# A 5x5 convolution moved from split 128-column matmuls to plain float32 on two tiles of 64 columns

## The chip, the cores and the metric

The kernel runs on one core of a Trainium2 chip. The metric is the time on the device in microseconds (us), median of three runs. TensorE multiplies, VectorE (DVE), ScalarE (ACT) and GpSimd (POOL) work on the on-chip memory, SBUF; TensorE's results land in PSUM; SP only issues DMAs. An instruction waits on semaphores, and each engine takes its instructions in the order of its program.

## The reference

```python
# B, C, H, W = 16, 256, 64, 64; DIM = 8; HEADS = 32
qkv = jnp.einsum('bchw,oc->bohw', x, w_qkv)                     # 768 channels
dw = conv(qkv, w_dw, 5x5, padding 2, one group per channel)
agg = einsum('bgihw,goi->bgohw', dw by groups of 8, w_pw)       # 96 groups of 8 channels
qkv_ms = jnp.concatenate([qkv, agg], axis=1)                    # 64 heads of q, k, v
q = relu(t[:, :, :8]); k = relu(t[:, :, 8:16]); v = t[:, :, 16:] plus a row of ones
vk = jnp.einsum('bhen,bhdn->bhed', v, k)
out = jnp.einsum('bhed,bhdn->bhen', vk, q)
out = out[:, :, :-1] / (out[:, :, -1:] + EPS)
y = jnp.einsum('bchw,oc->bohw', out, w_proj)                    # then batch norm
return x + y
```

All of it is float32.

## The kernel before

A product that must be as exact as float32 is done here by *splitting*: a matrix is stored as hi (rounded) and lo (the rest), and three matmuls of the faster type F32R add up hi x hi, lo x hi and hi x lo (`split_passes`).

**Part 0** (`phase0_weights`) prepares weights. The depthwise 5x5 and the pointwise 8x8 are multiplied into one 5x5 kernel of 8 by 8 channels for each of the 96 groups, laid into zeros of 11x11 and stored in DRAM (`kern_d`).

**Part 1** (`phase1_qkv`), for each of 16 images and each half of 128 channels: qkv by split matmuls (L582) into 24 banks of PSUM, 8 each for q, k, v. A ring of three banks is read in turn, even banks by ScalarE (L429), odd ones by VectorE (L506), into a stage tile that holds the picture as a *grid*: the 64x64 pixels sorted by their place in a patch of 4x4, 16 planes of 17x17 values, shifted by two. VectorE makes relu(q) (L515) from the stage of q. SP stores each stage tile (`grid_d`) and relu(q) (`q_d`). Then k and v are transposed in 18 units (L593) and vk is summed (L606, matmuls on 32 columns).

**Part 2** (`phase2_agg`) is the convolution. It runs over 32 heads; a head has 24 slots (parts k, v, q by 8 pairs of images). In a slot the input is 8 channels by 16 planes, 128 partitions, of two images; the output is 8 channels by 16 planes again. A patch of 4x4 outputs needs inputs of 2x2 patches, so there are four quadrants, each three split matmuls: 12 matmuls of 128x128 by 512 values (L985). Before them ScalarE makes grid_hi (L907), two displaced copies at once, and GpSimd and VectorE make grid_lo (L794, L816). VectorE builds the weights, *bands*, from windows of the stored kernels (L825, split at L833 and L835); a window is eight DMAs a part, each of which reads the kernel 16 times with a displacement (L732). SP loads grids (L771), one DMA for four images, in a ring of three. ScalarE reads the result (L915 for k and v, L920 for q). Slots 2 to 17 are followed by four transposes (L994) of what the slot two before left, slots 13, 15, 17 and 19 also by vk (L1009, 32 plain float32 matmuls on tiles of 32 columns). The transposes are read by ScalarE and VectorE in turn (L940, L848: even and odd units). ScalarE issues the store of relu(q) (L926) behind the read of the next slot.

**Part 3** (`phase3_out`) works on chunks of 512 pixels in the order of the planes: denominators (`dens`, L1396, plain float32 on four tiles of 32 columns), their inverses spread over the channels (L1408), q times them (L1294), the split projection (L1425), and VectorE's addition to x in the order of the picture (L1304):

```python
v = xy[par][:, kt, :].rearrange("p (by yo bx xo) -> p yo xo by bx", yo=PATCH, by=NB, bx=NB)
v = v[:, yo, xo:xo + 2]
nc.vector.tensor_tensor(v, ps_y[kt][:].rearrange("p (a b c) -> p a b c", a=2, b=NB), v,
                        ALU.add).then_inc(s_f, 1)
```

The order of every engine's work is written out by hand in its block; nothing schedules it.

Of the kernel before, what the change touches and what calls it, by code (L numbers as in the profile page):

```python
# [26 lines left out]
F32 = mybir.dt.float32  # L27
# [5 lines left out]
P = 128  # L33
C = 256
# [9 lines left out]
GS = NB + 1  # L44
GRID = GS * GS
STG = NPL * GRID
# [3 lines left out]
RWIN = KROW - 3 * PADK - 3  # L50
# [208 lines left out]
def phase1_qkv(nc, keep, x_d, grid_d, q_d, n_batch):  # L259
# [13 lines left out]
    assert NHB % RING == 0 and UNITS % GROUP == 0 and STG - UNITS * 2 * P <= GS  # L273
    with ExitStack() as ctx:
# [4 lines left out]
        stage = [m.sb(f"stage_{'qkv'[j]}", [P, NPL, GS, GS]) for j in range(PARTS)]  # L279
# [27 lines left out]
        s_qst = m.sem("relu_q_stored")  # L307
        LOADS = 16 * KT

# [6 lines left out]
        def placed(j, yo, xo, rows):  # L316

            yi, xi = (yo + 2) % PATCH, (xo + 2) % PATCH
            y0, x0 = int(yo >= 2) + rows.start, int(xo >= 2)
            return stage[j][:, yi * PATCH + xi:yi * PATCH + xi + 2, y0:y0 + rows.stop - rows.start, x0:x0 + NB]  # L320

        def placements(j, bank):

            yo, first = bank // 2, bank % 2 * (NB // 2)
            made = conv_bank(j, bank)[:].rearrange("p (by bx xo) -> p xo by bx", bx=NB, xo=PATCH)
            for xo in (0, 2):
                yield placed(j, yo, xo, slice(first, first + NB // 2)), made[:, xo:xo + 2]
# [19 lines left out]
        def unit_tile(j, u, t):  # L347

            at = (2 * u + t) * P
            return stage[j][:].rearrange("p a b c -> p (a b c)")[:, at:at + P]  # L350
# [6 lines left out]
        with nc.Block() as block:  # L357
            @block.sync
            def _(sp):
                def stores(b):  # L360
                    for half in range(KT):
                        hb = (b, half)
                        for j in range(PARTS):
# [6 lines left out]
                            sp.dma_start(grid_d[b, row:row + P, :],  # L370
                                         stage[j][:].rearrange("p a b c -> p (a b c)")).then_inc(s_st[j], 16)
# [6 lines left out]
                for j in range(PARTS):  # L378
                    sp.sem_inc(s_st[j], 16)
# [9 lines left out]
                for j in range(PARTS):  # L389
                    sp.wait_ge(s_st[j], 16 * (KT * n_batch + 1))  # L390
                sp.wait_ge(s_qst, 16 * (KT * n_batch + 1))

            @block.scalar
            def _(act):
# [18 lines left out]
                def body(b, last):  # L413
                    for half in range(KT):
                        hb = (b, half)
                        split = half == KT - 1 and not last
                        for j in range(PARTS):

                            act.wait_ge(s_zero, j + 1)
                            act.wait_ge(s_st[j], upto(hb, 16) + 16)  # L420
# [29 lines left out]
            def _(pool):  # L450
# [31 lines left out]
                for j in range(PARTS):  # L482
                    set_weights(0, j)
                    nc.gpsimd.memset(stage[j][:].rearrange("p a b c -> p (a b c)"), 0.0).then_inc(s_zero, 1)
# [6 lines left out]
            def _(dve):  # L491
# [17 lines left out]
                def relu_q(hb, yo):  # L509
# [3 lines left out]
                    for xo in (0, 2):  # L513
                        at = PATCH * yo + xo
                        nc.vector.tensor_scalar_max(qbuf[:, at:at + 2, :].rearrange("p a (b c) -> p a b c", c=NB),  # L515
                                                    placed(0, yo, xo, slice(0, NB)), 0.0).then_inc(s_q, 1)
# [12 lines left out]
                def body(b, last):  # L529
                    for half in range(KT):  # L530
                        hb = (b, half)
                        for j in range(PARTS):

                            dve.wait_ge(s_zero, j + 1)
                            dve.wait_ge(s_st[j], upto(hb, 16) + 16)
# [134 lines left out]
def phase2_agg(nc, keep, kern_d, grid_d, q_d, n_batch, n_heads):  # L670
# [8 lines left out]
    G32 = 4 * DIM  # L679
    VRING = 4  # L680
# [5 lines left out]
    RING = 3  # L686
    PART = (1, 2, 0)
    PRODUCT = [NPAIR + 5 + 2 * j for j in range(JOINT)]
    COLLECT = [s + 1 for s in PRODUCT]
    assert n_batch % CH == 0 and SLOTS % RING == 0 and CHUNKS % RING == 0  # L690
    with ExitStack() as ctx:
        m = Mem(nc, ctx)
        xin = [m.sb(f"grid_in{i}", [P, CH, GS, GS]) for i in range(RING)]
        gh = [m.sb(f"grid_hi{i}", [P, 2, 2 * GS, NB], F32R) for i in range(RING)]
        gl = [m.sb(f"grid_lo{i}", [P, 2, 2 * GS, NB], F32R) for i in range(RING)]
        win = [m.sb(f"window{jj}", [P, KROW]) for jj in range(PARTS)]
        bh = [m.sb(f"band_hi{jj}", [P, 4, DIM, PATCH, PATCH], F32R) for jj in range(PARTS)]
# [809 lines left out]
```

## Time and profile before

| | us |
|---|---|
| median of three runs (lowest, highest) | 5126.34 (5125.04, 5126.77) |
| the profiled execution, its own time | 5125.32 |
| its span, first to last instruction | 5123.2 |
| TensorE busy | 4976.6 (97%) |
| VectorE, ScalarE, GpSimd busy | 2795.9, 2450.4, 2378.2 |
| mean granted TensorE clock | 0.992 of full |

The busy shares are averages over three parts with different limits. A matmul's recorded duration overlaps the next one's, so the pace of TensorE is read from the distance between starts. A plain float32 matmul that is no transpose leaves two records in the trace.

### The profile page before, as it was taken

How to read it: one execution, taken by the hardware profiler on the slowest of the kernel's cores; microseconds unless marked ns; L12 is line 12 of the kernel's file. 1: busy time of each engine (PE TensorE's matmuls, PEld its weight loads, DVE VectorE, ACT ScalarE, POOL GpSimd, SP SyncE). 2: the span in 40 equal slices, each digit the busy share in tenths (PEclk: the TensorE clock that was granted, in tenths of full speed). 3: DMA queues.
4: the chain of work that ended last, by engine and by line, in shares of the span. 5: the costliest groups of instructions: out<-in, count | busy, mean ns of one | idle time of the engine just before them, and what ended most of it. 6: DMA issues, size and time to landing. Idle time of an engine off the chain costs nothing. (4 is left out here: it accounts for less than half of the span.)

```text
span 5123.2 us, 115971 instructions
## 1 busy us (share of the span) xinstructions
PE 4976.6 (97%) x41044; PEld 3910.9 (76%) x41044; DVE 2795.9 (55%) x5530; ACT 2450.4 (48%) x4038; POOL 2378.2 (46%) x1615
## 2 busy tenths in 40 slices
PE   7999999999998999999999999999999899999998
PEld 5888787887876888888888888888888666666666
DVE  5443444444334544544545445445445488888887
ACT  3334334333334555555555555555555454555554
POOL 2213213123114555555555555555555366666666
PEclk9999999999998999999999999999999999999999
DMA  5655655655544444444444444444444467777775
GB/s 233 258 211 248 262 224 240 260 230 246 230 204 131 129 140 140 129 142 138 129 144 138 134 142 132 136 143 129 137 142 131 156 247 262 262 264 267 263 262 197
DMA packets 390196, 975.26 MB, mean 190 GB/s; under 512 B 20288, under 2 KB 283296, under 8 KB 361376
## 3 DMA queue, kind: packets, MB, share of 16 engines
q1 hardware_dynamic: 318720, 905.93, 49.6%
q10 hardware_dynamic: 71424, 68.66, 4.1%
q8 instruction: 29, 0.48, 0.0%
q14 instruction: 23, 0.19, 0.0%
HBM read 542.94 MB, written 431.58 MB: 190 GB/s over the span
## 5 line engine op out<-in xcount | busy, mean ns | idle before, releaser
L794 POOL TENSOR_TENSOR grid_lo<-grid_in,grid_hi 128x544 fp32r<-128x544 f32 x768 | 1339.6, 1746 | 1165.4 <-ACT grid_hi L907 1165.3
L985 PE MATMUL ps_conv<-grid_hi,band_hi 128*128 128x512 f32 x3072 | 1262.7, 411 | 22.0 <-POOL grid_lo L794 20.7
L985 PE MATMUL ps_conv<-grid_hi,band_lo 128*128 128x512 f32 x3072 | 1213.5, 395 | 0.0
L985 PE MATMUL ps_conv<-grid_lo,band_hi 128*128 128x512 f32 x3072 | 1212.7, 395 | 0.0
L816 DVE TENSOR_TENSOR grid_lo<-grid_in,grid_hi 128x544 fp32r<-128x544 f32 x768 | 604.6, 787 | 1072.6 <-ACT grid_hi L907 1072.1
L907 ACT ACTIVATE grid_hi<-grid_in 128x1088 fp32r<-128x1088 f32 x768 | 853.4, 1111 | 58.5 <-issue 51.0
L985 PEld LDWEIGHTS ps_conv<-grid_hi,band_hi 128*128 128x128 f32 x3072 | 577.1, 188 | 145.0 <-issue 22.9
L985 PEld LDWEIGHTS ps_conv<-grid_lo,band_hi 128*128 128x128 f32 x3072 | 577.5, 188 | 138.7
L985 PEld LDWEIGHTS ps_conv<-grid_hi,band_lo 128*128 128x128 f32 x3072 | 580.1, 189 | 113.0
L582 PE MATMUL ps_qkv<-xh,wq_hi_of_half 128*128 128x512 f32 x1536 | 615.8, 401 | 20.7 <-DVE xl L556 12.6
L915 ACT ACTIVATE kv_agg<-ps_conv 128x512 f32<-128x512 f32 x512 | 305.9, 597 | 672.6 <-PE ps_conv L985 672.5
L582 PE MATMUL ps_qkv<-xl,wq_hi_of_half 128*128 128x512 f32 x1536 | 604.6, 394 | 0.0
L582 PE MATMUL ps_qkv<-xh,wq_lo_of_half 128*128 128x512 f32 x1536 | 604.0, 393 | 0.0
L1163 POOL TENSOR_TENSOR q_norm_lo<-q_raw,q_norm_hi 128x512 fp32r<-128x512 f32 x320 | 415.2, 1331 | 248.4 <-ACT q_norm_hi L1192 248.4
L462 POOL CAST wq_hi_of_half<-wq_hi 128x256 fp32r<-128x256 f32 x96 | 40.2, 419 | 1024.7 <-PE ps_qkv L582 1001.4
L1425 PE MATMUL ps_y<-q_norm_hi,mt_hi 128*128 128x512 f32 x1024 | 415.9, 406 | 40.3 <-DVE x_y L1304 40.3
L1425 PE MATMUL ps_y<-q_norm_hi,mt_lo 128*128 128x512 f32 x1024 | 402.6, 393 | 0.0
L1425 PE MATMUL ps_y<-q_norm_lo,mt_hi 128*128 128x512 f32 x1024 | 401.5, 392 | 0.0
L582 PEld LDWEIGHTS ps_qkv<-xh,wq_hi_of_half 128*128 128x128 f32 x1536 | 289.1, 188 | 95.4 <-DVE stage_q L506 20.1
L920 ACT ACTIVATE q_agg<-ps_conv 128x512 f32<-128x512 f32 x256 | 153.3, 599 | 403.6 <-PE ps_conv L985 275.7
L582 PEld LDWEIGHTS ps_qkv<-xl,wq_hi_of_half 128*128 128x128 f32 x1536 | 289.5, 188 | 61.2
L582 PEld LDWEIGHTS ps_qkv<-xh,wq_lo_of_half 128*128 128x128 f32 x1536 | 289.6, 189 | 58.8
(124 smaller groups left out, 6947.9 us busy)
## 6 DMA issues: line engine op xcount, KB each, us to landing
grid_in<-grid SPq DMA_DIRECT2D x384, 578.0 KB, 4.0
q_raw<-relu_q SPq DMA_DIRECT2D x80, 1024.0 KB, 9.5
grid<-stage_q SPq DMA_DIRECT2D x32, 2312.0 KB, 6.9
grid<-stage_k SPq DMA_DIRECT2D x32, 2312.0 KB, 6.9
grid<-stage_v SPq DMA_DIRECT2D x32, 2312.0 KB, 7.8
xraw<-in_x SPq DMA_DIRECT2D x32, 2048.0 KB, 10.6
relu_q<-qbuf SPq DMA_DIRECT2D x32, 2048.0 KB, 11.2
relu_q<-q_agg ACTq DMA_DIRECT2D x256, 256.0 KB, 2.5
```

The costliest lines, as they stand in the source:

```text
L462: last = nc.gpsimd.tensor_copy(now[:, j], keep[which][:, :, at:at + P])
L582: last = nc.tensor.matmul(conv_bank(j, bank)[:], w, mv, start=(k == 0), stop=(k == PARTS * KT - 1))
L794: nc.gpsimd.tensor_tensor(gl[s % RING][:, 0], columns(s, 0), gh[s % RING][:, 0].bitcast(F32), ALU.subtract).then_inc(s_gl, 1)
L816: nc.vector.tensor_tensor(gl[s % RING][:, 1], columns(s, 1), gh[s % RING][:, 1].bitcast(F32), ALU.subtract).then_inc(s_gr, 1)
L907: nc.scalar.activation(gh[s % RING][:], both_columns(s), ACT.Copy).then_inc(s_gh, 1)
L915: nc.scalar.activation(kvf[s % 3][:], ps_c[s % RING][:], ACT.Relu if jj == 0 else ACT.Copy).then_inc(s_ev, 1)
L920: nc.scalar.activation(qf[pair % 2][:].rearrange("p b n -> p (b n)"), ps_c[s % RING][:], ACT.Relu).then_inc(s_ev, 1)
L985: last = nc.tensor.matmul(ps_c[s % RING][:], w, mv, start=(k == 0), stop=(k == 11))
L1163: nc.gpsimd.tensor_tensor(nl[c % 2][:, t], qraw(c)[:, t], nh[c % 2][:, t].bitcast(F32), ALU.subtract).then_inc(s_nl, 1)
L1425: last = nc.tensor.matmul(ps_y[kt][:], w, mv, start=(t == 0 and i == 0), stop=(t == T - 1 and i == 2))
```

## The change

The convolution takes another shape. A slot's input is now 8 channels by 16 places again, but the places are 2 rows by 8 columns of pixels: the left four columns of an octet on partitions 0 to 63, the right four on 64 to 127. The output is also 2 rows by 8 columns, of which the left half (side 0) falls on 64 columns of TensorE and the right half (side 1) on the other 64. Five taps in a column need three strips of two rows, so a slot is 3 strips x 2 sides = 6 matmuls of 128x64 by 512 values, in plain float32 without a split. Side 1 reads a copy of the grid that is displaced by one octet on one half of the partitions.

- Part 1: the stage tile has two sections, of 34x9 and 34x8 values, in all as many as before; a bank is placed by three copies (2, 4 and 2 of its eight columns) and relu(q) is made by four operations. SP stores a stage tile by two DMAs to two tensors. At the start of each image SP also issues two DMAs that copy six groups' kernels from DRAM to DRAM in eight displacements (`displaced_d`).
- Part 2: a window is one DMA (2 x 64 rows of 953 values); no splits of grids or bands. SP loads the left grid to its own tile (64 partitions) and the right grid straight into `grid`, four chunks deep. ScalarE copies the left part, VectorE copies it displaced and displaces the right one; a part's band is eight copies. GpSimd has nothing left but one memset.
- Part 3: q of the convolution comes from a tensor of its own, so a chunk of q is three loads instead of one; the addition to x steps by 8 pixels in runs of 8 instead of by 4 in runs of 16.

```diff
@@ phase1_qkv @@
-        def placed(j, yo, xo, rows):
-            yi, xi = (yo + 2) % PATCH, (xo + 2) % PATCH
-            y0, x0 = int(yo >= 2) + rows.start, int(xo >= 2)
-            return stage[j][:, yi * PATCH + xi:yi * PATCH + xi + 2, y0:y0 + rows.stop - rows.start, x0:x0 + NB]
+        def placed(j, yo, x, n, rows):
+            at = yo % 2 * PATCH + (x + 2) % PATCH
+            ys = slice(1 + yo // 2 + 2 * rows.start, 1 + yo // 2 + 2 * rows.stop - 1, 2)
+            if (x + 2) // PATCH == 1:
+                v = stage[j][:, STG0:].rearrange("p (k t x) -> p k t x", t=ROWS, x=COLS1)
+                return v[:, at:at + n, ys]
...
-            for xo in (0, 2):
-                yield placed(j, yo, xo, slice(first, first + NB // 2)), made[:, xo:xo + 2]
+            for x, n in ((0, 2), (2, 4), (6, 2)):
+                yield placed(j, yo, x, n, slice(first, first + NB // 2)), made[:, x:x + n]
...
+                def displace(b):
+                    rows, copies = (d[bass.ds(b * GROUPS, GROUPS)] for d in (kern_d, displaced_d))
+                    for y in range(2):
+                        src = bass.AP(tensor=rows.tensor, offset=rows.offset + y * PADK,
+                                      ap=[[KROW, GROUPS * DIM], [1, PATCH], [1, RWIN]])
+                        to = copies[:, :, y * PATCH:(y + 1) * PATCH, 0:RWIN]
+                        sp.dma_start(to.rearrange("g i d k -> (g i) d k"), src).then_inc(s_disp, 16)
...
@@ phase2_agg @@
         def load_window(eng, h, jj):
-            for i in range(DIM):
-                row = kern_d[h * PARTS + PART[jj], i]
-                src = bass.AP(tensor=row.tensor, offset=row.offset,
-                              ap=[[PADK, PATCH], [1, PATCH], [1, RWIN]])
-                eng.dma_start(win[jj][i * NPL:(i + 1) * NPL, 0:RWIN], src).then_inc(s_win[jj], 16)
+            row = kern_d[h * PARTS + PART[jj], 0, 0]
+            src = bass.AP(tensor=row.tensor, offset=row.offset, ap=[[0, 2], [KROW, G64], [1, RWIN]])
+            eng.dma_start(win[jj][:, 0:RWIN], src).then_inc(s_win[jj], 16)
...
-                    sp.wait_ge(s_gl, h * SLOTS + 2 * c + 2)
-                    sp.wait_ge(s_gr, h * SLOTS + 2 * c + 2)
+                    sp.wait_ge(s_conv, h * SLOTS + 2 * c + 2)
...
+                def displaced_copy(h, s):
+                    dve.wait_ge(s_left[ring(s % SLOTS)], turn(h, s))
+                    to, made = left_part(s % SLOTS, 1)
+                    nc.vector.tensor_copy(to, made)
+                    dve.wait_ge(s_right[ring(s % SLOTS)], turn(h, s))
+                    v = grid[ring(s % SLOTS)][G64:, :, images(s)]
+                    nc.vector.tensor_copy(v[:, 1].rearrange("p b n -> p (b n)"),
+                                          v[:, 0].rearrange("p b n -> p (b n)")).then_inc(s_gr, 1)
...
+                def left_copy(h, s):
+                    act.wait_ge(s_left[ring(s % SLOTS)], turn(h, s))
+                    to, made = left_part(s % SLOTS, 0)
+                    nc.scalar.activation(to, made, ACT.Copy).then_inc(s_gl, 1)
...
-                    for a in range(2):
-                        for b in range(2):
-                            ws = [v[jj][:, 2 * a + b].rearrange("p o y x -> p (o y x)") for v in (bh, bl)]
-                            xs = [v[s % RING][:, b].rearrange("p (t y) x -> p t (y x)", t=2)[:, :, a * NB:a * NB + PLANE]
-                                  for v in (gh, gl)]
-                            for w, mv in split_passes(ws[0], ws[1], xs[0], xs[1]):
-                                last = nc.tensor.matmul(ps_c[s % RING][:], w, mv, start=(k == 0), stop=(k == 11))
-                                k += 1
+                    for r in range(STRIPS):
+                        for side in range(2):
+                            x = grid[ring(s)][:, side, images(s), r * COLS1:r * COLS1 + PLANE]
+                            last = nc.tensor.matmul(ps_c[s % RING][side * G64:(side + 1) * G64, :],
+                                                    band[jj][:, side, r], x, start=(r == 0), stop=(r == STRIPS - 1))
                     last.then_inc(s_conv, 1)
...
@@ phase3_out @@
-                    v = xy[par][:, kt, :].rearrange("p (by yo bx xo) -> p yo xo by bx", yo=PATCH, by=NB, bx=NB)
-                    v = v[:, yo, xo:xo + 2]
+                    v = xy[par][:, kt, :].rearrange("p (t y j a x) -> p a y x t j", y=2, j=COLS1, a=2, x=PATCH)
+                    v = v[:, c // 4, c // 2 % 2, xo:xo + 2]
```

On TensorE, in part 2, a slot of the k part with the transposes behind it (ps_conv is the slot's bank of PSUM, ps_tr the transposes' bank). Before:

```order
L985 MATMUL ps_conv<-grid_hi,band_hi 128x512
L985 MATMUL ps_conv<-grid_hi,band_lo 128x512
L985 MATMUL ps_conv<-grid_lo,band_hi 128x512
L985 MATMUL ps_conv<-grid_hi,band_hi 128x512
L985 MATMUL ps_conv<-grid_hi,band_lo 128x512
L985 MATMUL ps_conv<-grid_lo,band_hi 128x512
L991 REGISTER_ALU
L992 ISA
L994 MATMUL ps_tr<-ident,kv_agg 128x128 x4
L974 REGISTER_ALU
L985 MATMUL ps_conv<-grid_hi,band_hi 128x512
```

and now:

```order
L973 MATMUL ps_conv<-grid,band 64x512 x6
L979 REGISTER_ALU
L980 ISA
L982 MATMUL ps_tr<-ident,kv_agg 128x128 x4
L973 MATMUL ps_conv<-grid,band 64x512 x6
```

The places of transposes and of vk in the row are the same; what stands between them went from twelve matmuls with 128 output rows (the last six are shown) to six with 64.

On VectorE, in part 1, an odd bank of q and its relu. Before:

```order
L506 COPY stage_q<-ps_qkv 128x2x8x16 x2
L339 ISA
L341 REGISTER_ALU
L515 TENSOR_SCALAR qbuf<-stage_q 128x512 x2
L504 REGISTER_ALU
L506 COPY stage_q<-ps_qkv 128x2x8x16 x2
```

and now:

```order
L529 COPY stage_q<-ps_qkv 128x2x8x8
L529 COPY stage_q<-ps_qkv 128x4x8x8
L529 COPY stage_q<-ps_qkv 128x2x8x8
L351 ISA
L353 REGISTER_ALU
L539 TENSOR_SCALAR qbuf<-stage_q 128x32x8 x4
```

Nothing changed places; four instructions became seven.

## Rows read from the trace of the kernel before

**Rows 1.** Busy time by stretch: the stretch, its length, engines, clock, DMA share, GB/s.

```profile
60.00:1546.00 1486.00, 1465.86 (x15896) 1186.21 (x15895) 603.83 (x1667) 540.38 (x1444) 351.09 (x304) 1.00 0.57 237
1546.00:4080.00 2534.00, 2503.43 (x19660) 2027.30 (x19664) 1256.35 (x2784) 1380.95 (x1801) 1339.83 (x769) 0.99 0.46 136
4080.00:5123.00 1043.00, 978.96 (x5392) 675.93 (x5384) 896.16 (x988) 511.03 (x750) 665.59 (x512) 0.98 0.68 253
```

**Rows 2.** Timeline of TensorE in part 2: start, duration in us, what, how many.

```profile
2001.64 0.48 PE L985 MATMUL ps_conv<-grid_hi,band_hi 128*128 128x512 f32 x1
...
2004.88 0.48 PE L985 MATMUL ps_conv<-grid_hi,band_hi 128*128 128x512 f32 x1
...
2808.21 0.40 PE L985 MATMUL ps_conv<-grid_hi,band_hi 128*128 128x512 f32 x1
...
2811.00 0.40 PE L985 MATMUL ps_conv<-grid_hi,band_hi 128*128 128x512 f32 x1
```

**Rows 3.** The same timeline, where a vk product follows the transposes.

```profile
2007.77 0.60 PE L994 MATMUL ps_tr<-ident,kv_agg 128*128 128x128 f32 x4
2008.29 0.76 PE L1009 MATMUL ps_vkb<-vt_agg,kt_agg 128*32 128x33 f32 x64
2009.00 0.48 PE L985 MATMUL ps_conv<-grid_hi,band_hi 128*128 128x512 f32 x1
```

**Rows 4.** The convolution's line: ns min/median/max, first and last start in us.

```profile
L985 PE MATMUL ps_conv<-grid_hi,band_hi x3072: 391/397/791, 1572.2 to 4061.4; 128*128 128x512 f32 x192
```

**Rows 5.** Timeline of TensorE in part 3, around the denominators.

```profile
4299.77 0.39 PE L1425 MATMUL ps_y<-q_norm_lo,mt_hi 128*128 128x512 f32 x1
...
4302.49 0.40 PE L1425 MATMUL ps_y<-q_norm_lo,mt_hi 128*128 128x512 f32 x1
...
4303.93 1.06 PE L1396 MATMUL ps_den<-q_raw,sden 128*32 128x512 f32 x8
4304.81 1.04 PE L1396 MATMUL ps_den<-tail,sden 128*32 128x512 f32 x8
4305.78 0.50 PE L1425 MATMUL ps_y<-q_norm_hi,mt_hi 128*128 128x512 f32 x1
4306.12 0.40 PE L1425 MATMUL ps_y<-q_norm_hi,mt_lo 128*128 128x512 f32 x1
```

**Rows 6.** Timeline of TensorE in part 1, transposes behind a vk product.

```profile
1539.22 0.44 PE L593 MATMUL ps_t<-ident,stage_k 128*128 128x128 f32 x2
1539.50 0.38 PE L593 MATMUL ps_t<-ident,stage_v 128*128 128x128 f32 x2
```

**Rows 7.** VectorE's groups by form: busy us, mean ns, idle before, releaser.

```profile
L816 DVE TENSOR_TENSOR grid_lo<-grid_in,grid_hi 128x544 fp32r<-128x544 f32 x768 | 604.6, 787 | 1072.6 <-ACT grid_hi L907 1072.1
L1304 DVE TENSOR_TENSOR x_y<-ps_y,x_y 128x512 f32<-128x512 f32 x256 | 269.1, 1076 | 58.3 <-PE ps_y L1425 58.2
...
L1294 DVE TENSOR_TENSOR q_raw<-q_raw,ps_rec 128x512 f32<-128x512 f32 x320 | 201.1, 685 | 2.2 <-PE ps_rec L1408 2.2
L825 DVE COPY band<-window 128x32 f32<-128x32 f32 x1024 | 162.0, 238 | 12.8 <-DMA window<-kernels 12.8
...
L506 DVE COPY stage_v<-ps_qkv 128x256 f32<-128x256 f32 x256 | 96.8, 420 | 254.9 <-PE ps_qkv L582 254.9
...
L848 DVE COPY vt_agg<-ps_tr 128x512 f32<-128x512 f32 x128 | 88.3, 690 | 72.8 <-PE ps_tr L994 72.8
```

**Rows 8.** Waits: who for whom, us in total, times, longest.

```profile
ACT q_agg L920 <- DMA relu_q<-q_agg: 127.9, 80, 3.4
...
PE ps_y L1425 <- DVE x_y L1304: 40.3, 30, 1.7
```

**Rows 9.** DMA issues: count, KB each, median us from issue to landing.

```profile
relu_q<-q_agg ACTq DMA_DIRECT2D x256, 256.0 KB, 2.5
```

**Rows 10.** Timeline at the start of part 2.

```profile
1552.41 16.56 ACTq L732 DMA_DIRECT2D window<-kernels  x24
...
1572.19 0.79 PE L985 MATMUL ps_conv<-grid_hi,band_hi 128*128 128x512 f32 x1 [20.74 <-POOL grid_lo L794]
```

**Rows 11.** Timeline of part 1 at the turn of two halves.

```profile
799.40 0.76 DVE L515 TENSOR_SCALAR qbuf<-stage_q 128x512 f32<-128x512 f32 x2
799.42 0.51 PE L582 MATMUL ps_qkv<-xh,wq_hi_of_half 128*128 128x512 f32 x1 [0.39 <-DVE stage_q L506]
```

More of the change, by code:

```diff
@@ L278, in phase1_qkv @@
         xl = m.sb("xl", [P, KT, PATCH, NB, W], F32R)
-        stage = [m.sb(f"stage_{'qkv'[j]}", [P, NPL, GS, GS]) for j in range(PARTS)]
+        stage = [m.sb(f"stage_{'qkv'[j]}", [P, STG]) for j in range(PARTS)]
         qbuf = m.sb("qbuf", [P, NPL, PLANE])
@@ L686, in phase2_agg @@
     RING = 3
+    DEEP = 4
+    STRIPS = 3
     PART = (1, 2, 0)
@@ new lines, in taps, with band_part @@
+        def taps(jj, half, copy, y):
+            w = win[jj][half * G64:(half + 1) * G64].rearrange("p (o u w) -> p u o w", o=DIM, u=PADK)
+            at = 3 + (PATCH if half != copy else 0)
+            us = slice(3 - y, 3 - y + 2 * STRIPS, 2)
+            return w[:, us, :, slice(at, at - PATCH if at >= PATCH else None, -1)]
+        def band_part(jj, half, copy, y):
+            v = band[jj][half * G64:(half + 1) * G64, copy]
+            if jj == 2:
+                return v.rearrange("p r (o y x) -> p r y o x", o=DIM, y=2)[:, :, y]
+            return v.rearrange("p r (y o x) -> p r y o x", o=DIM, y=2)[:, :, y]
@@ L788, in _ @@
             def _(pool):
-                def grid_lo(h, s):
-                    pool.wait_ge(s_gh, h * SLOTS + s + 1)
-                    s = s % SLOTS
-                    nc.gpsimd.tensor_tensor(gl[s % RING][:, 0], columns(s, 0), gh[s % RING][:, 0].bitcast(F32),
-                                            ALU.subtract).then_inc(s_gl, 1)
-                def body(h, last):
-                    for s in range(SLOTS):
-                        if s + 2 < SLOTS or not last:
-                            grid_lo(h, s + 2)
@@ L837, in odd_unit, with make_band @@
+                def make_band(h, jj):
+                    dve.wait_ge(s_win[jj], h * 16 + 16)
+                    for half in range(2):
+                        for copy in range(2):
+                            for y in range(2):
+                                last = nc.vector.tensor_copy(band_part(jj, half, copy, y), taps(jj, half, copy, y))
+                    last.then_inc(s_band, 1)
                 def odd_unit(h, u):
@@ L944, in body @@
                         if s + 2 < SLOTS or not last:
-                            grid_hi(h, s + 2)
+                            left_copy(h, s + 2)
                         read_conv(h, s)
```

219 lines of the change are left out of this document (94 added, 125 removed).

## The prediction

> **What bounds the kernel now.** I read the table of three stretches first: part 1 with the qkv product (60 to 1546 us), part 2 with the convolution (to 4080), part 3 with the output (to 5123) [rows 1]. TensorE is busy 2503 of part 2's 2534 us at full clock, while VectorE, ScalarE and GpSimd stand near half. So part 2, half of the time, is TensorE's own row of instructions, and taking work off the other engines pays nothing there. Part 3 is bound by TensorE with VectorE close behind (896 of 1043 us).
>
> In the timeline of part 2 a slot is twelve convolution matmuls. One without transposes runs from 2808.21 to 2811.00, 2.79 us, 0.233 a matmul; one with four transposes from 2001.64 to 2004.88, 3.24 us [rows 2]. A transpose is 0.108, so going over to them and back costs nothing (2.79 + 0.43 = 3.22). A slot that also has a vk product lasts from 2004.88 to 2009.00, 4.12 us [rows 2, 3]. A head has 24 slots: 7 plain, 13 with transposes, 3 with transposes and vk, 1 (slot 19) with vk alone, 2.79 + 0.88 = 3.67. That is 19.5 + 42.1 + 12.4 + 3.7 = 77.7 us; the trace has (4061.4 + 0.7 - 1572.2) / 32 = 77.8 [rows 4].
>
> **The convolution's matmuls.** Removed: 12 of 128 columns a slot. Added: 6 in plain float32, each on 64 columns, three on either half of them. No row shows a tile of 64 columns. The nearest is dens in part 3 (L1396): plain float32, 128 rows, 512 values, tiles of 32 columns. Its 8 matmuls leave 16 records, so a plain float32 matmul is two passes over its tile; they start in two lots of eight, at 4303.93 and 4304.81, and the next line at 4305.78 [rows 5]. A lot takes 0.88 us: two passes of 0.44, on four tiles at once (one after another it would be 3.5 us). I put some 0.02 of it on the first pass of a stay and 0.43 on the others. Six matmuls on two tiles are three such pairs of passes. I take 0.432 a pass, for the two runs of 256 values that an operand has here, and get 6 x 0.432 = 2.59 us for a slot against 2.79. The bounds are 0.430 (dens, to which it is nearest in kind) and 0.466, twice the convolution's present 0.233.
>
> Here a rule speaks against the change. Dens loses nothing by running four tiles side by side [rows 5]. The Trainium skill, "TensorE: Matmul & The Clock Gate", section "Measured speedup vs the span model", has 2.38 times for three column tiles of 512 values, which is 79% of three; by that a slot would be an estimated 6 x 0.86 / 1.58 = 3.27 us.
>
> **New on TensorE's path: changes of the tiling.** Today the convolution runs on the whole array, as the transposes do. Afterwards it runs on half columns, and every lot of transposes is a trip out and back. Into narrow columns: four transposes from 2007.77 are over at 2008.20, vk starts at 2008.29, 0.09 late [rows 3]; with the longer first pass 0.12. Out of them: the passes of dens should be over at 4304.81 + 0.86 = 4305.67, the next line starts 0.11 later, and its second matmul follows after 0.34 where 0.227 is the pace (12 gaps in 2.72 us before), another 0.11 [rows 5]. Toward transposes the second part is less: after a vk product the first two pairs of transposes are 0.28 apart where 0.22 is the pace [rows 6], so 0.11 + 0.06 = 0.17. The lower bound for both is zero (as between convolution and transposes now), if 64 columns are no change of tiling; the upper bound is 0.22 each.
>
> Slot with transposes: 2.59 + 0.17 + 0.43 + 0.12 = 3.31 us, *more* than 3.24. The vk product's 0.88 is 0.09 in, 0.60 of work and some 0.20 out; the way out to 64 columns I price as a way in, 0.12, so a slot with both is 2.59 + 0.17 + 0.43 + 0.09 + 0.60 + 0.12 = 4.00 against 4.12, and slot 19 is 3.40 against 3.67. A head: 7 x 2.59 + 13 x 3.31 + 3 x 4.00 + 3.40 = 76.6 against 77.7. Gain 1.14 us a head, times 32: **36 us**.
>
> **The other engines of part 2**, which must stay hidden. ScalarE has grid_hi halved to left_copy. GpSimd's 1340 us [rows 1] go away; they were not the bound. VectorE: grid_lo (0.79) becomes two copies of as many values, at most 1.6 us a slot, and with an odd unit (0.69) every other slot it stays under 2.0 of 2.59. A part's bands become 8 small copies of 96 values in place of 16 of 32 (0.24 each) or 4 of 128 and two splits: 2 to 4 us for eight slots [rows 7]. Loads of grids are two for one of the same bytes, asked for four chunks ahead instead of three: hidden. The stores of q: ScalarE's read of slot s waits for the store issued after the read of s-1, a cycle of about 0.15 + 2.5 + 0.15 = 2.8 us, which today sits at the slot's 2.79 (80 waits, 127.9 us) and will be over 2.59 [rows 8, 9]. It falls behind 0.2 us a slot for eight slots, 1.7 us; three banks of PSUM carry two slots, 5.2. So zero; with that cover gone it would be 8 x 0.2 x 32 = 51 us.
>
> **The start of part 2.** ScalarE issues 24 window loads from 1552.41 for 16.56 us and only then makes grid_hi; TensorE's first matmul is at 1572.19, 20.7 us late [rows 10]. Afterwards it issues three. The first band needs one window (0.5 MB) and the first grids (0.6 MB); at part 3's 253 GB/s [rows 1] and with 2.5 us to land [rows 9] they are there by 1559 or 1560, then come copies of 3 us: TensorE starts near 1563. Gain **9 us** (bounds 5 and 13).
>
> **Part 1.** Added: on ScalarE and VectorE three copies a bank instead of two, of the same values; VectorE's relu of q in 4 operations for 2. A copy of 256 values takes 0.420 and 512 values 0.685 (L1294) [rows 7], so the fixed part is at most 0.155. It shows only at the turn of the halves, where TensorE waited 0.39 us for bank 1 and went on at 799.42, as the copy ended and the relu began at 799.40 [rows 11]: 31 turns x 0.08 to 0.155 = 2.5 to 5, I take **+4 us**. Behind it the relu (0.76, then at most 0.76 + 0.31 = 1.1) and the copy of bank 3 (0.9) must be done 2.8 us later, and are. The displaced kernels: two DMAs of 0.73 MB an image from DRAM to DRAM on SP's queue, ahead of the stage stores. Read and written they are 2.9 MB in an image's 93 us: part 1's 237 GB/s become 268, and part 3 runs at 253 [rows 1]. A stage tile is free for a half of 46 us and its 2.3 MB take about 10, so zero; up to 1 us an image, 16, if one ends late.
>
> **Part 3.** Two more load issues a chunk on SP, which does nothing else: zero. The final addition x_y (L1304) steps through SBUF by 32 bytes in runs of 8, where it had 16 bytes and runs of 16. It takes 1076 ns, and L1294's product of as many unbroken values 685 [rows 7]: the step already costs 0.39. I leave it at 1076, since runs as such are free (L506 reads and writes runs of 16 and takes what half of L1294's values would); the other bound is twice the excess.
>
> What SBUF does with the wider step only a page states. By "SBUF — State Buffer" of the Trainium skill, section "Door 1: The DMA port swizzle", the note on cachelines, a line has 16 bytes and each access to a new line pays; both steps open a new line each time, so the sum stays as it is. The trace agrees as far as it goes, 1076 against 685 [rows 7].
>
> **Sum.** The profiled execution took 5125.3 us (span 5123.2 and 2.1 around it), 1.0 under the median of the three. 5125.3 - 36 - 9 + 4 = 5084; against the median, 5085.
>
> **Rivals.**
> - *The pass keeps the convolution's present pace* (slower). Its operand is two runs of 256 values and TensorE takes 0.233, against 0.227 in L1425 with one run [rows 2, 5]; if that and the rest belong to the operand and not to the weights of 128 columns, a pass costs up to 0.466: 24 x 6 x 0.034 x 32 = +157, 5242 us. Against it: dens has 0.430. It decides from 0.441 on, where the switches eat the gain. 14%.
> - *Changing between 64 and 128 columns is free.* Then 16 x 0.17 + 13 x 0.12 = 4.3 us a head come back, 137 in all: 4948 us. Against it rows 3, 5 and 6, which all show a gap; for it, only that no row has 64 columns. 10%.
> - *x_y gets twice its excess*: 256 x 0.39 = 100 us on an engine that is 86% full and for which TensorE already waits 40 us [rows 8]; half to all of it shows: 5135 to 5185 us. 10%.
> - *Two tiles overlap worse than four do.* A quarter of the way from side by side (0.43) to one after another (0.86) a pass costs 0.545, a slot 3.27 and 768 slots 0.68 each more: some 5600 us. Against it the lots of rows 5, where nothing is lost. 3%. (The skill's measured speedup, above, would be this case.) *They don't overlap at all*: 5.16 a slot, about 7060 us. 3%.
> - *The stores of q, the stage stores or a grid load come late*: +15 to +50, 5100 to 5135 us. 8%.
>
> **How the numbers follow.** The forecast has 52%; its own range, a pass of 0.430 to 0.437 and switches a quarter cheaper or dearer, is 5055 to 5112. To hold eight in ten the range takes in x_y, the late stores, half of the pace rival, and switches half as dear (5084 - 69): 5010 to 5190. Within 0.2% (10 us, about what a measurement of this kernel can tell from no change) lie the upper edge of the forecast, part of the late stores and the pace rival around 0.441: 0.12. Faster 0.64, slower 0.24.
>
> **What would show it.** In the profile after: passes of the convolution 0.43 apart on both halves at once; 3.31 us for a slot with transposes and 2.59 for one without; the first pass after transposes 0.09 late; a head of 76.6 us; the first convolution near 1563; x_y at about 1.08 us. The forecast is wrong if the passes stand at 0.44 or more, if the slots with transposes come out at 3.0 or 3.6, or if TensorE waits for a copy in part 2 at all.

## The result and the profile after

| us | before | after |
|---|---|---|
| median (lowest, highest) | 5126.56 (5125.04, 5128.36) | 5338.94 (5335.55, 5346.09) |
| ratio, 95% interval | | 1.0416 (1.0398, 1.0434) |
| span of the profiled execution | 5123.2 | 5344.4 |
| first to last qkv product (part 1) | 34.6 to 1533.3 | 33.4 to 1533.8 |
| first to last convolution (part 2) | 1572.2 to 4061.9 | 1573.8 to 4271.7 |
| first to last projection (part 3) | 4105.6 to 5110.0 | 4318.1 to 5331.2 |

The changed kernel is 4.2% slower, where 5085 us and at most 5190 were forecast. The whole loss is in part 2: 2697.9 us where 2489.7 stood. The busy times by stretch, the same columns as in [rows 1]:

```profile
60.00:1546.00 1486.00, 1464.49 (x15885) 1184.08 (x15884) 645.24 (x2290) 565.78 (x1819) 351.63 (x304) 1.00 0.62 253
1546.00:4200.00 2654.00, 2476.24 (x19024) 905.61 (x19024) 1037.58 (x2898) 1003.68 (x1745) 0.21 (x1) 0.97 0.52 126
```

TensorE has *less* to do in part 2 and no longer fills it: 2476 of 2654 us, where it was 2503 of 2534. All the helpers are less busy too. So this is a wait. But the row of matmuls itself went as forecast. The timeline of TensorE in part 2 of the kernel after, where [rows 2] and [rows 3] showed before:

```profile
2800.44 2.79 PE L973 MATMUL ps_conv<-grid,band 128*64 128x512 f32 x12
2803.16 0.66 PE L982 MATMUL ps_tr<-ident,kv_agg 128*128 128x128 f32 x4
2803.75 2.80 PE L973 MATMUL ps_conv<-grid,band 128*64 128x512 f32 x12
...
2834.51 0.76 PE L997 MATMUL ps_vkb<-vt_agg,kt_agg 128*32 128x33 f32 x64
2835.22 5.57 PE L973 MATMUL ps_conv<-grid,band 128*64 128x512 f32 x24
2843.86 6.64 PE L973 MATMUL ps_conv<-grid,band 128*64 128x512 f32 x22 [3.07 <-ACT grid L900]
```

A slot with transposes lasts from 2800.44 to 2803.75, 3.31 us as computed. The last row is the news: two plain slots after the vk product of slot 19, TensorE stands still for 3.07 us. The distances of slot starts, as medians over 32 heads, say it for the whole part: 2.57 us for a plain slot (2.59 forecast), 3.31 with transposes (3.31), 4.01 to 4.13 with vk too (4.00), 3.39 for slot 19 (3.40); but 6.01 for slot 21, 4.30 for slot 22 and 5.05 for slot 1, which are plain.

TensorE is held by ScalarE (`grid` L900 is ScalarE's copy of the left grid). What holds ScalarE stands in the waits, who for whom, us in total, times, longest:

```profile
ACT q_agg L913 <- DMA relu_q_agg<-q_agg: 575.1, 174, 8.3
PEld ps_conv L973 <- ACT grid L900: 280.3, 159, 22.1
...
PE ps_conv L973 <- ACT grid L900: 145.5, 53, 3.5
```

ScalarE waits 575.1 us for the stores of q, against 127.9 in [rows 8]. The DMA issues (count, KB each, median us from issue to landing) have the store at 3.8 us, against 2.5 in [rows 9]:

```profile
relu_q_agg<-q_agg ACTq DMA_DIRECT2D x256, 256.0 KB, 3.8
```

One head close up. SP's issues first, then ScalarE's timeline:

```profile
2908.51 0.55 SPq L753 DMA_DIRECT2D window<-kernels_displaced  x1
```

```profile
2914.20 0.60 ACT L913 ACTIVATE q_agg<-ps_conv 128x512 f32<-128x512 f32 x1 [1.52 <-PE ps_conv L973]
2914.33 0.38 ACTq L919 DMA_DIRECT2D relu_q_agg<-q_agg  x1
2914.76 0.66 ACT L900 ACTIVATE grid<-grid_left 64x544 f32<-64x544 f32 x1
2922.98 0.60 ACT L913 ACTIVATE q_agg<-ps_conv 128x512 f32<-128x512 f32 x1 [7.56 <-DMA relu_q_agg<-q_agg]
2923.12 0.38 ACTq L919 DMA_DIRECT2D relu_q_agg<-q_agg  x1
```

The store issued at 2914.33 lands 8.6 us later. Between lies the window load of 2908.51. Its 128 packets of 3812 bytes go out from 2910.7 to 2922.7, 12 us, at most thirteen or fourteen in a microsecond and each some 153 ns long (13 x 0.153 = 2.0): two packets are in work at a time, not sixteen. The window's DMA has a pattern of `[[0, 2], [KROW, 64], [1, RWIN]]`: its first dimension is 2. If the store goes over all sixteen DMA engines, a sixteenth of it on each, two of these shares must get past the window's packets, and it has landed only when the last of its packets has. Its own records fit that: of its 256 packets of 1024 bytes, 224 are through between 2915 and 2917 us, and the last 32, which are two engines' share of sixteen, come between 2919 and 2922.4. The first store of a head takes 8.5 us in the median over the heads, the second 5.8; the longest of all takes 9.4.

The loads of the two other windows stand at slots 2 and 10 of a head. There are no stores of q there, and the slots beside them keep their 3.31 us.

### The profile page after: what moved, and what is told of

Same layout as the page of the kernel before. It is cut to its first block and busy times, and to the rows that moved or that the text cites. A ratio compares the mean times of both kernels' runs of the same rounds, so it can differ in the third digit from the quotient of the medians.

```text
span 5344.4 us, 113880 instructions
## 1 busy us (share of the span) xinstructions
PE 5036.1 (94%) x41044; PEld 2830.0 (53%) x41044; DVE 2674.7 (50%) x6362; ACT 2132.1 (40%) x4422; POOL 1039.5 (19%) x847
## 5 line engine op out<-in xcount | busy, mean ns | idle before, releaser
L973 PE MATMUL ps_conv<-grid,band 128*64 128x512 f32 x9216 | 2183.6, 615 | 178.2 <-ACT grid L900 145.5
L973 PEld LDWEIGHTS ps_conv<-grid,band 128*64 128x64 f32 x9216 | 627.7, 140 | 1333.3 <-issue 1043.2
L607 PE MATMUL ps_qkv<-xh,wq_hi_of_half 128*128 128x512 f32 x1536 | 614.9, 400 | 20.8 <-DVE xl L581 11.4
L900 ACT ACTIVATE grid<-grid_left 64x544 f32<-64x544 f32 x768 | 497.3, 648 | 53.0 <-ACT q_agg L913 27.3
L913 ACT ACTIVATE q_agg<-ps_conv 128x512 f32<-128x512 f32 x256 | 152.9, 597 | 770.5 <-DMA relu_q_agg<-q_agg 575.1
L851 DVE COPY kt_agg<-ps_tr 128x512 f32<-128x512 f32 x128 | 88.6, 692 | 696.9 <-PE ps_tr L982 696.9
L982 PEld LDWEIGHTS ps_tr<-ident,kv_agg 128*128 128x128 f32 x2048 | 214.5, 140 | 415.9 <-issue 415.9
L825 DVE COPY grid<-grid_left 64x544 f32<-64x544 f32 x768 | 333.6, 434 | 129.2 <-DMA grid_left<-grid_left 111.0
L828 DVE COPY grid<-grid 64x544 f32<-64x544 f32 x768 | 338.9, 441 | 69.9 <-DMA grid<-grid_right 60.4
L982 PE MATMUL ps_tr<-ident,kv_agg 128*128 128x128 f32 x2048 | 336.1, 287 | 0.0
L851 DVE COPY vt_agg<-ps_tr 128x512 f32<-128x512 f32 x128 | 88.6, 692 | 481.7 <-PE ps_tr L982 481.7
L1296 DVE TENSOR_TENSOR x_y<-ps_y,x_y 128x512 f32<-128x512 f32 x256 | 290.8, 1160 | 46.6 <-PE ps_y L1417 45.3
## 6 DMA issues: line engine op xcount, KB each, us to landing
window<-kernels_displaced SPq DMA_DIRECT2D x93, 476.5 KB
```

The lines of the kernel that those rows point to most:

```text
L607: last = nc.tensor.matmul(conv_bank(j, bank)[:], w, mv, start=(k == 0), stop=(k == PARTS * KT - 1))
L825: nc.vector.tensor_copy(to, made)
L828: nc.vector.tensor_copy(v[:, 1].rearrange("p b n -> p (b n)"), v[:, 0].rearrange("p b n -> p (b n)")).then_inc(s_gr, 1)
L851: nc.vector.tensor_copy(dst, src).then_inc(s_tr[1], 1)
L900: nc.scalar.activation(to, made, ACT.Copy).then_inc(s_gl, 1)
L913: nc.scalar.activation(qf[pair % 2][:].rearrange("p b n -> p (b n)"), ps_c[s % RING][:], ACT.Relu).then_inc(s_ev, 1)
```

## The experiments

The theory: a load whose pattern begins with a dimension of 2 is served by two DMA engines; it takes 12 us instead of 3 to 5, and a store of q that meets it comes late by its rest; ScalarE waits, and behind the three banks of PSUM so does TensorE. The rivals: more bytes, or more loads, are what makes the stores late; the window or the grids themselves are late; or a plain slot of 2.57 us is too short for the stores in any case. The first four runs had the before at 5121.92 us (13 runs), the next four at 5123.57 (21), the last two at 5121.11 (13); beside the changed kernel it had 5126.56. So differences between kernels of different groups are uncertain by some 5 us. Starts, slots and heads below are those of each kernel's profiled execution.

### The window in two loads of 64 rows

```diff
-            src = bass.AP(tensor=row.tensor, offset=row.offset, ap=[[0, 2], [KROW, G64], [1, RWIN]])
-            eng.dma_start(win[jj][:, 0:RWIN], src).then_inc(s_win[jj], 16)
+            src = bass.AP(tensor=row.tensor, offset=row.offset, ap=[[KROW, G64], [1, RWIN]])
+            for half in range(2):
+                eng.dma_start(win[jj][half * G64:(half + 1) * G64, 0:RWIN], src).then_inc(s_win[jj], 16)
```

> The changed kernel, but a window is loaded by two DMAs whose slowest dimension is the 64 rows, instead of one whose slowest dimension is the two halves; same bytes, same place. Theory A (a window load whose slowest dimension is 2 runs on two of the 16 DMA engines for 12 us, and the stores of q queue behind it there): the 3812-byte packets start at over 80 a us instead of 13, the store of q lands in about 2.5 to 3 us, a head takes 76.6 us as the last one already does, the first convolution is near 1563, and the time is 5339 - 31 x 8 - 10 = 5080 to 5095 us. Rival B (a slot of 2.59 us is shorter than the 2.8 us cycle of a q store, whatever the windows do): the stores keep up as badly, over 5250 us. Rival C (grid loads four chunks deep crowd the stores out): unchanged, 5339 us.

Measured: **5098.05 us** (5096.49 to 5100.73), 0.9956 (0.9939, 0.9972) of the kernel before. The bytes and their packets are the same and 241 us are gone (5338.94 - 5098.05; 5080 to 5095 us had been expected). The same waits and issues of this kernel:

```profile
ACT q_agg L914 <- DMA relu_q_agg<-q_agg: 117.6, 62, 3.6
```

```profile
relu_q_agg<-q_agg ACTq DMA_DIRECT2D x256, 256.0 KB, 2.3
window<-kernels_displaced SPq DMA_DIRECT2D x186, 238.2 KB, 4.8
```

The first head lasts 78.6 us and every other 76.7 to 76.9 (76.6 forecast), and the first convolution starts at 1564.8 (1563 forecast; 1573.8 in the changed kernel, where the first window comes over two engines as well).

### Four buffers for q instead of two, the window untouched

```diff
-        qf = [m.sb(f"q_agg{i}", [P, 2, PLANE]) for i in range(2)]
+        qf = [m.sb(f"q_agg{i}", [P, 2, PLANE]) for i in range(4)]
-                        act.wait_ge(s_qst[pair % 2], h * (16 * NPAIR // 2) + 16 * (pair // 2 + 1))
+                        act.wait_ge(s_qst[pair % 4], h * (16 * NPAIR // 4) + 16 * (pair // 4 + 1))
```

> The changed kernel with its windows as they are, but four buffers for q instead of two, so that ScalarE's read of slot s waits for the store of s-4. Theory A: the stores are as slow as before (3.8 us median, 8 us beside a window), but 4 slots of cover, 10 us, hide them; what remains is what the narrow window load does to grid loads directly. If the stores of q are the only way in which it reaches TensorE: 5085 to 5105 us. If grid loads are hit as well: 5110 to 5250 us. Rival C expects the latter too, rival B 5085 to 5105 us, with fast and slow windows alike.

Measured: **5121.93 us** (5117.82 to 5124.48), 0.9999 (0.9989, 1.0009). The stores land even later (4.6 us), and nobody waits for them: heads of 76.8 us again from the second on. So from there window and grids, though late, cost TensorE nothing, and in this kernel the store of q is the one thing through which the slow load acts. The time lies in the range that was given for "grid loads are hit as well", but not for that reason: the 24 us over the run above are the start, first convolution at 1575.7 instead of 1564.8 and first head 93.9 us instead of 78.6, where the first bands wait for their windows.

### The kernel before with one more load a part, narrow or wide

A load of 466 KB to a spare tile beside each window, once with the first dimension of 2 and once with 128:

```diff
+            row = kern_d[h * PARTS + PART[jj], 0]
+            src = bass.AP(tensor=row.tensor, offset=row.offset, ap=[[0, 2], [1, 64], [1, RWIN]])
+            eng.dma_start(spare[jj][:, 0:RWIN], src).then_inc(s_more[jj], 16)
```

The wide one differs in the pattern alone:

```diff
-            src = bass.AP(tensor=row.tensor, offset=row.offset, ap=[[0, 2], [1, 64], [1, RWIN]])
+            src = bass.AP(tensor=row.tensor, offset=row.offset, ap=[[1, 128], [1, RWIN]])
```

> The kernel before, unchanged but for one more DMA a part and head, behind the window: 488 KB from the stored kernels to a spare tile that nobody reads, in the form of the changed kernel's window (slowest dimension 2). Theory A: it takes 12 us on two DMA engines, the stores of q beside it land 5 us and more late, ScalarE and then TensorE wait, and a head goes from 77.7 to 80 to 86 us: 5190 to 5400 us. Rivals B and C lay it to the shorter slot or the deeper ring, which aren't here: within 10 us of 5126.

> As the run before, with the same bytes in the same number of packets, but the slowest dimension of the load is the 128 rows. Theory A: 16 engines share it, 1 to 3 us, no wait that TensorE sees: within 10 us of 5126. If instead the bytes as such crowd the stores out, it is as slow as the run with the narrow load.

Measured: narrow **5535.96 us**, 1.0807 (1.0789, 1.0825); wide **5180.72 us** (5176.48 to 5185.42), 1.0119 (1.0102, 1.0136). The same packets cost 414 us in one shape and 59 in the other. Both forecasts missed: the narrow load was to end at 5400 us at most, the wide one to change nothing. The waits with the narrow load, then with the wide one:

```profile
ACT q_agg L934 <- DMA relu_q<-q_agg: 557.3, 183, 7.1
...
ACT grid_hi L921 <- DMA grid_in<-grid: 310.8, 62, 6.9
...
PE ps_conv L999 <- POOL grid_lo L808: 214.3, 116, 20.7
```

```profile
ACT q_agg L934 <- DMA relu_q<-q_agg: 298.9, 165, 5.0
```

With the narrow load the store of q is not the only way to TensorE. ScalarE also waits 310.8 us for loads of grids, a wait that neither the kernel before nor the wide load shows; they land in 8.8 us (median) instead of 4.0. And slots 9 and 10, where no q is stored, last 4.88 and 4.17 us (median) instead of 3.22. So part of the 414 us comes through the grids, whose ring is three deep here and four in the changed kernel; how much was not measured by itself. The run shows that the shape costs more than the bytes, not that its cost always takes the way over the stores.

With the wide load only the wait for the store grows: it lands in 3.4 us instead of 2.5, and more than doubles ScalarE's wait. So bytes as such do cost here, a seventh of what the narrow shape costs, and the kernel before had little room left at this place.

### The window in two loads again, cut by columns

Was it the shape, or that one load became two?

```diff
-            src = bass.AP(tensor=row.tensor, offset=row.offset, ap=[[KROW, G64], [1, RWIN]])
-            for half in range(2):
-                eng.dma_start(win[jj][half * G64:(half + 1) * G64, 0:RWIN], src).then_inc(s_win[jj], 16)
+            for k0, k1 in ((0, RWIN // 2), (RWIN // 2, RWIN)):
+                src = bass.AP(tensor=row.tensor, offset=row.offset + k0, ap=[[0, 2], [KROW, G64], [1, k1 - k0]])
+                eng.dma_start(win[jj][:, k0:k1], src).then_inc(s_win[jj], 16)
```

> The changed kernel with its window loaded by two DMAs that cut the 953 columns in two and leave the pattern as it is: a first dimension of 2 (both halves of the partitions), then 64 rows. The version with two DMAs of 64 rows each took 5098 us. Theory: what counts is that a pattern whose first dimension is 2 is served by two DMA engines only, whatever the number of DMAs. The packets are then half as long and twice as many, their landing stays at 10 us or more, the stores of q wait as in the changed kernel: 5290 to 5400 us. Rival: what counted was that one load became two; then the window lands in about 5 us and the time is 5095 to 5125.

Measured: **5358.13 us** (5349.65 to 5369.11), 1.0464 (1.0446, 1.0482). Two loads with the first dimension of 2 are as bad as one. From the first to the last packet of a window (median over the heads, from the packets' records):

```
kernel                               packets   us from first to last
changed kernel                           128   11.4
two loads of 64 rows                     128    2.6
two loads by columns, [0, 2] kept        256   11.8
```

### The narrow load, but elsewhere

On the changed kernel:

```diff
-                            if c == min((jj + 1) * CHUNKS // PARTS, CHUNKS - 1) and not last:
+                            if c == (4, 8, 6)[jj] and not last:
```

> The changed kernel with its window load as it is, on two engines, but part q's window asked for with chunk 6 instead of chunk 11, which is about slot 6 of a head instead of slot 16. No window load then stands beside the stores of q (slots 17 to 24). Theory: the loss comes from the stores of q that share the two busy engines with the load; it goes away with the meeting, and what stays over the version with the window in two is the late first band (10 us at the start, 15 in the first head): heads of 76.8 to 77.3 us, 5115 to 5135 us in all. Rival: the narrow loads hold up the grid loads or the convolution wherever they stand; then heads stay at 82 us or more and the time above 5250.

Measured: **5130.46 us** (5122.91 to 5140.1), 1.0014 (1.0004, 1.0024). The load still takes 12 us, and 208 of the 241 us are gone since it no longer meets the stores. Most heads last 76.7 to 76.9 us; five last 79.3 to 81.1, and the first 93.8. The moved load is not quite free: ScalarE now waits 156.4 us for loads of the left grid, against 2.9 in the changed kernel, of which TensorE sees little.

### The addition's wide step alone

The kernel before, with only the new indexing of x_y: a step of 32 bytes for 16, and runs of 8 values for 16. Its pixels land in the wrong order.

> The kernel before, with one edit: the addition x_y of part 3 steps through SBUF by 32 bytes in runs of 8, as in the changed kernel (its pixels land in another order than the reference's, so the output is wrong in order). Theory: the step alone is what made x_y 1160 ns instead of 1076 in the changed kernel and stretched part 3 from 1004.5 to 1012 or 1013 us. Then x_y takes 1150 to 1185 ns here, part 3 grows by 6 to 12 us, and the kernel takes 5130 to 5138 us. Rival: part 3 grew because q comes by three loads a chunk and the stores compete for the queues; then x_y is 1076 to 1100 ns here and the time is within 3 us of the kernel before.

Measured: **5134.9 us** (5131.34 to 5137.04), 1.002 (1.0011, 1.0029). VectorE's group by form, where [rows 7] have 1076 ns:

```profile
L1304 DVE TENSOR_TENSOR x_y<-ps_y,x_y 128x512 f32<-128x512 f32 x256 | 290.9, 1161 | 45.5 <-PE ps_y L1425 44.1
```

Part 3 (first to last projection) takes 1012.1 us against 1004.5, and 1013.1 in the changed kernel. So the new indexing is 7.6 of the 8.6 us that part 3 lost; the added loads of q cost 1 us at most. The edit changes the step and the length of the runs together, so which of the two costs the 85 ns is not shown.

### Fewer changes of the tiling

On the kernel with the window in two: transposes behind every second slot, eight at a time. The same on the kernel before, as a control.

```diff
-                        if 2 <= s < UNITS + 2:
+                        if 2 <= s < UNITS + 2 and s % 2 == 1:
+                            transposes(h, s - 3)
                             transposes(h, s - 2)
```

> The changed kernel with its window loaded by two DMAs of 64 rows, and besides the transposes behind every second slot only, eight at a time instead of four. It halves TensorE's trips from 64-column tiles to the whole array and back: 8 a head instead of 16. Theory: a trip costs a fixed 0.30 us (0.09 in and 0.20 or so out, at whatever number of transposes lies between), so 8 x 0.29 = 2.3 us a head or 75 us in all come back: heads of 74.4 to 74.5 us, 5015 to 5035 us in all. Rival 1: the gaps belong to each transpose group's own first weights or to the wait for its bank of PSUM, not to the change of tiling; then they come back only in part and the time is 5060 to 5100. Rival 2: transposes in lots of eight make ScalarE and VectorE late, and TensorE waits for a bank of transposes: above 5100.

> Control for the kernel with paired transposes: the kernel before, whose convolution and transposes run on the same whole array, with transposes behind every second slot only, eight at a time. Theory: going over to transposes and back costs nothing there, so there is nothing to save: 5120 to 5133 us, heads of 77.7 to 77.9 us. Rival: if each group of transposes costs something of its own wherever it stands (a first weight load, the bank), this one gains 10 to 75 us as well. A loss of more than 5 us would be ScalarE or VectorE late with the two lots that follow one another.

> The kernel with the window in two DMAs and the paired transposes, and q's read buffer four deep instead of two. A plain slot is 2.58 us, less than a store of q takes from issue to landing and back into its buffer (2.8 to 3). Theory: three banks of PSUM already take up that deficit over the eight slots of the part q, so four buffers change nothing: within 5 us of the kernel without them. Rival: the stores of q still cost TensorE 0.2 us a slot at the end of a head; then 8 x 0.2 x 32 = up to 50 us less.

Measured: with two buffers for q **5150.23 us** (5145.89 to 5153.27), 1.0048 (1.0034, 1.0062); the control **5119.51** (5114.14 to 5124.29), 0.9989 (0.998, 0.9998); with four buffers **5018.18** (5017.15 to 5018.44), 0.979 (0.9777, 0.9804).

With four buffers the slots did what the theory says: every head but the first lasts 74.3 us (74.4 forecast), against 76.8 with sixteen trips; 2.5 us for eight trips less are 0.31 a trip. The control's heads go from 77.70 to 77.55, so transposes have almost no such price where the tiling stays the same.

But with two buffers the heads are 78.5 us. That forecast, 5015 to 5035 us, missed by 115 us, and I had given the four buffers 5 us where they bring 132. The time is above the 5100 us of the second rival, but no bank of transposes is waited for. ScalarE's waits with two buffers, and its timeline in part q:

```profile
ACT q_agg L914 <- DMA relu_q_agg<-q_agg: 450.4, 179, 3.8
```

```profile
1865.82 0.40 ACTq L920 DMA_DIRECT2D relu_q_agg<-q_agg  x1
...
1869.85 0.60 ACT L914 ACTIVATE q_agg<-ps_conv 128x512 f32<-128x512 f32 x1 [2.92 <-DMA relu_q_agg<-q_agg]
1869.98 0.38 ACTq L920 DMA_DIRECT2D relu_q_agg<-q_agg  x1
...
1872.15 0.60 ACT L914 ACTIVATE q_agg<-ps_conv 128x512 f32<-128x512 f32 x1 [1.08 <-DMA relu_q_agg<-q_agg]
1872.30 0.38 ACTq L920 DMA_DIRECT2D relu_q_agg<-q_agg  x1
```

```profile
1865.04 0.61 SPq L801 DMA_DIRECT2D grid_left<-grid_left  x1
1865.83 0.60 SPq L801 DMA_DIRECT2D grid<-grid_right  x1
1871.04 0.60 SPq L801 DMA_DIRECT2D grid_left<-grid_left  x1
```

Every other store is issued 0.8 to 1.3 us behind the first of a pair of grid loads (1865.82 behind 1865.04, 1872.30 behind 1871.04) and holds ScalarE for 4.0 us; the one between (1869.98) for 2.2. Two stores take 6.5 us where two slots take 5.2. By slot 23 ScalarE is some 5 us late, which is all that three banks cover, and TensorE then stands in slots 1 and 2 of the next head (5.09 and 4.31 us instead of 2.57). In the kernel without the pairing the waits stay at 117.6 us.

Why there and not here, with plain slots of the same length, the traces show. The first store of a head follows ScalarE's read in slot 17. First with the pairing, then without:

```profile
1857.88 0.60 ACT L914 ACTIVATE q_agg<-ps_conv 128x512 f32<-128x512 f32 x1 [1.35 <-PE ps_conv L974]
1858.54 0.60 ACT L933 ACTIVATE vt_agg<-ps_tr 128x512 f32<-128x512 f32 x1
1858.70 0.38 ACTq L920 DMA_DIRECT2D relu_q_agg<-q_agg  x1
```

```profile
1856.21 0.60 ACT L914 ACTIVATE q_agg<-ps_conv 128x512 f32<-128x512 f32 x1 [1.52 <-PE ps_conv L974]
1856.34 0.38 ACTq L920 DMA_DIRECT2D relu_q_agg<-q_agg  x1
```

The pairing put the read of transposes (L933) into slot 17, ahead of the store. SP issues its grid loads as the same slot's convolution ends, so the store now comes behind them instead of with them. Medians over the 32 heads, in us:

```
                                      two loads of   paired,       paired,
                                      64 rows        two buffers   four buffers
first store, issued after left grid   -0.03          0.65          0.65
  issue to landing                    2.20           4.40          4.41
third store, issued after left grid   0.00           0.55          0.00
  issue to landing                    2.14           4.46          2.22
```

A store issued with the left grid's load lands in 2.2 us, one issued 0.6 us later in 4.4. With two buffers the late landing makes ScalarE wait, so its third store is again behind a load, and so on; with four nobody waits and the third store is back in time. No run moved the store alone, so this is read from the traces and not tested.

## Why the prediction was wrong

**The failed step** is the one on the stores of q, "So zero; with that cover gone it would be 8 x 0.2 x 32 = 51 us", together with the load of the window, whose start and bytes I counted and whose shape I did not. The cycle "0.15 + 2.5 + 0.15" rests on the median landing of [rows 9], taken in a kernel without any narrow load. [rows 8] itself has waits of up to 3.4 us, longer than a landing of 2.5 can make. In the changed kernel the first store of a head, behind the window load, takes 8.5 us in the median and the next 5.8. The cover was judged rightly (5.2 us in three banks); what it had to cover was not: beyond it TensorE lost 5 to 10 us in every head from the second to the last but one. The prediction's own sign came with it, TensorE waiting for a copy in part 2. The rival that names late stores had "+15 to +50" and 8%; it was this one that came, with +241 us (5338.94 - 5098.05).

The view that could have shown it is the diff: `[[0, 2], [KROW, G64], [1, RWIN]]` against `[[PADK, PATCH], [1, PATCH], [1, RWIN]]`. The windows before began with a dimension of 4 and had 58 KB each, so no trace of before has a long narrow load. The Trainium skill, "DMA: Bandwidth & Descriptors", section "Why a DMA increments its semaphore by 16 and not by 1", says that the number of engines is the largest number up to 16 that divides the slowest dimension above one on both sides. By that rule the load has two engines, and this case agrees: 11.4 us with the 2 ahead, 2.6 with 64. I had not weighed it.

**What held.** A pass of 0.43 us with both halves at once, so a plain slot of 2.57 (2.59); the trip out and back at 3.31 - 2.57 - 0.43 = 0.31 (0.29); vk slots up to 0.13 over the 4.00; a head of 76.8 (76.6) once the stores are out of the way. Part 2 is then 2458.1 us, 31.6 less than before, where 36 were forecast. The start at 1564.8 (1563), but only with the window in two; over two engines it is 1573.8 and the first head costs 15 to 20 us more, which the "9 us" left out. Part 1 is 2 us longer (+4), which isn't clear of its spread: five kernels with the old part 1 have 1498.6 to 1501.8 us. So the rivals of the pace, of free changes and of poor overlap are refuted.

**What was mis-sized.** x_y, "I leave it at 1076": it takes 1160, and part 3 is 8 us longer. The change made the step wider and the runs shorter at once; the prediction called both free, and at least one is not. The note of the Trainium skill that I drew on ("SBUF — State Buffer", section "Door 1: The DMA port swizzle"), that each access to a new line of 16 bytes pays, would leave both steps alike; it does not explain 1076 against 1161 ns, though no run here separates the step from the runs. The bound of twice the excess was far too high (84 ns measured, not 390). In the rival of poor overlap a quarter of the way from 0.43 to 0.86 is 0.54 and not 0.545; 0.545 and 3.27 belong to the 79%. With the window in two the stretches of the profiled executions differ by -7.4 (first convolution at 1564.8 instead of 1572.2, part 1 in it) - 31.6 (part 2) + 3.5 (between parts 2 and 3, which I had at zero; the cause is open) + 7.9 (part 3) = -27.6 us; forecast were -5, -36, 0 and 0. Against the before of its own group that kernel gains 24 us (5121.92 - 5098.05), not the 41 that I forecast.

## What to carry to other kernels

Read every new DMA's pattern, not only its bytes: with a first dimension of 2 this load took four times as long as with 64, and it delayed the stores that met it (and, in the kernel before, the grid loads too), since a transfer has landed only with its last packet. Where a transfer's landing closes a cycle of a buffer, hold its slowest landing beside the period and not its median. Look too at what is issued just before it: 0.6 us decided between 2.2 and 4.4 us. Give the buffer depth before making the period shorter: four buffers brought 132 us behind the pairing. Before it, heads are 76.8 us with two buffers and the window in two and 76.8 with four and the window in one, so there was next to nothing to gain. On column tiles, count the trips between tilings (0.31 us each): grouping them, together with four buffers, gave the best kernel of this study, 5018 us, 2.1% under the kernel before.

## What the runs showed of the hardware

- A load of 476.5 KB in 128 packets: 11.4 us when its pattern begins with a dimension of 2, 2.6 us when with 64. Cut into 256 shorter packets over the same two engines it stays at 11.8.
- The store of q in the kernel with such a load: median 3.8 us from issue to landing instead of 2.3; the first of a head, right beside the load, 8.5 instead of 2.2.
- A store of 256 KB issued together with a 306 KB load: 2.2 us to landing; issued 0.6 us behind it: 4.4.
- Plain float32 on tiles of 64 columns: two passes of 0.43 us for 512 values, the two tiles side by side, six matmuls in 2.57 us, as fast a pass as the four tiles of dens in [rows 5] (0.44). A trip to the whole array and back costs 0.31 us, at four transposes as at eight.
- VectorE's addition of 512 values in SBUF: 1076 ns at a step of 16 bytes in runs of 16, 1161 ns at 32 bytes in runs of 8.
